# Weight-unit parts in two buffers, scores in one, and the expert stage's gate and register loads in another order

### What does this kernel compute?

```python
x = x + xattn(layernorm(x), ctx_1024)        # x 128x32x256, ctx 128x257x256, 16 heads of 16, relative bias
x = x + attn(layernorm(x))                   # per sequence: exp(keys@Wka), cumulative sums over 32 tokens, times values
x = x + moe(layernorm(x))                    # 4096 tokens, 8 experts, top 2 (sparse mixer)

# xattn, for each of 128 sequences
scores = q @ k.T + bias                      # 16 heads, 32 x 257
out = (softmax(scores) @ v) @ wo
# moe
h = silu(x @ w1[e]) * (x @ w3[e])            # 256 -> 1024
out = sum over the two chosen e of gate[e] * (h @ w2[e])
```

### Which lines change?

The high and low parts of a weight unit get two buffers each, with a store semaphore for each buffer. The biased scores go from two buffers to one. In the expert stage the gate and owner of tile t are picked in step t, not at the end of step t-1, and GpSimd reads the six register values for the weight transfers ahead of its wait for the scatter before, not after it has issued the gather.

```diff
-        sc = sb("scores_biased", [P, 2, GROUPS, S])
+        sc = sb("scores_biased", [P, GROUPS, S])
...
-        unit = split("unit", [P, 512])
+        unit = split("unit", [P, 2, 512])
...
-                    sp.dma_start(d["wsplit"][row, :, at % PCOLS:at % PCOLS + 512], unit[part][:].bitcast(F32)).then_inc(s_ust, 16)
+                    sp.dma_start(d["wsplit"][row, :, at % PCOLS:at % PCOLS + 512], unit[part][:, w % 2].bitcast(F32)).then_inc(s_ust[w % 2], 16)
...
-                pool.tensor_tensor(unit[1][:], unit_raw[:, w % 2], unit[0][:].bitcast(F32), ALU.subtract).then_inc(s_ulo, 1)
+                pool.tensor_tensor(unit[1][:, w % 2], unit_raw[:, w % 2], unit[0][:, w % 2].bitcast(F32), ALU.subtract).then_inc(s_ulo, 1)
...
-                    pool.wait_ge(s_ust, 2 * 16 * UNITS)
+                    for stored in s_ust:
+                        pool.wait_ge(stored, 16 * UNITS)
...
-                    act.activation(pr[:, n % 2, g, :], sc[:, n % 2, g, :], ACT.Exp, bias=nmax[:, n % 2, g:g + 1],
+                    act.activation(pr[:, n % 2, g, :], sc[:, g, :], ACT.Exp, bias=nmax[:, n % 2, g:g + 1],
...
-                after(act, s_ust, 2 * 16 * w)
-                act.copy(unit[0][:], unit_raw[:, w % 2]).then_inc(s_uhi, 1)
+                after(act, s_ust[w % 2], 2 * 16 * (w // 2))
+                act.copy(unit[0][:, w % 2], unit_raw[:, w % 2]).then_inc(s_uhi, 1)
...
-                    after(dve, s_exp, GROUPS * (n - 2) + g + 1)
+                    after(dve, s_exp, GROUPS * (n - 1) + g + 1)
                     alone(dve, m)
-                    dve.tensor_tensor_reduce(out=sc[:, n % 2, g, :], in0=psc[g][:, 0:S], in1=negbias[:, g, :],
+                    dve.tensor_tensor_reduce(out=sc[:, g, :], in0=psc[g][:, 0:S], in1=negbias[:, g, :],
...
+            def places(t):
+                return [(table(n + "_src", t, PARTS * E - count), table(n + "_dst", t, 2 * PARTS - count),
+                         table(n + "_some", t, 1), count) for n, count in (("part", 1), ("whole", PARTS))]
+
-            def load_next(t):
+            def load_next(t, where):
                 pool.wait_ge(s_w2, NFH * t + 1)
                 pool.wait_ge(m["s_wload"], 2 * 16 * PARTS + 32 * t)
                 alone(pool, m)
-                for n in ("part", "whole"):
-                    count = 1 if n == "part" else PARTS
-                    src, to = table(n + "_src", t, PARTS * E - count), table(n + "_dst", t, 2 * PARTS - count)
+                for src, to, some, count in where:
                     pool.dma_start(m["wbuf"][:, bass.ds(to, count), :], d["wsplit"][bass.ds(src, count)].rearrange("j p n -> p j n"),
-                                   cond=table(n + "_some", t, 1), bounds_check="skip_entire_dma").then_inc(m["s_wload"], 16)
+                                   cond=some, bounds_check="skip_entire_dma").then_inc(m["s_wload"], 16)
...
+                    where = places(t)
                     pool.wait_ge(s_own, t + 1)
                     after(pool, s_added, 16 * t)
...
-                    load_next(t)
+                    load_next(t, where)
...
                         keep_xT(t + 1, (u + 1) % 2)
+                    if not (isinstance(J, int) and J == 0 and u == 0):
+                        pick_gate(J, t, u)
                     keep_hT(t, 0)
                     gated(t, 1)
                     keep_hT(t, 1)
-                    if is_tile(t + 1):
-                        pick_gate(J + u, t + 1, (u + 1) % 2)
```

More of the change, by code:

```diff
@@ L1648, in build @@
             "s_wload": sem("expert_weights_loaded"),
-            "s_ust": sem("unit_stored"),
+            "s_ust": [sem("unit_stored0"), sem("unit_stored1")],
             "s_pad": sem("pad_row_ready"),
```

### What does the profiler show before the change?

One profiled execution on the slowest core, in us unless ns is written; L12 is line 12 of the kernel. 1 busy time (PEld: TensorE's weight loads), 2 busy tenths in 40 slices (PEclk: granted clock), 3 DMA queues, 4 the chain that ended last, 5 costly groups with the idle time before them and its releaser, 6 DMA issues. The chain is left out here.

```text
span 1991.5 us, 44543 instructions
## 1 busy us (share of the span) xinstructions
PE 1721.4 (86%) x12685; PEld 1504.0 (76%) x12686; DVE 1086.2 (55%) x3093; ACT 895.4 (45%) x2199; POOL 973.5 (49%) x1570
## 2 busy tenths in 40 slices
PE   5788888988988978978888885599999999999997
PEld 4687777767777767768767764488888888888887
DVE  4455575775775775775765676534333333343443
ACT  3565656655655656556655642122222222222222
POOL 3466657577576577586586574222222222222222
PEclk8888998988988999989988987699999999999999
DMA  5434334334335235234334224513232433324110
GB/s 160 133 108 127 112 91 125 95 117 125 95 114 135 85 113 143 86 117 132 91 113 129 97 96 176 184 44 134 75 127 70 164 104 102 132 74 159 37 43 13
DMA packets 129250, 217.93 MB, mean 109 GB/s; under 512 B 19352, under 2 KB 82382, under 8 KB 125008
## 3 DMA queue, kind: packets, MB, share of 16 engines
q1 hardware_dynamic: 114032, 139.77, 24.1%
q0 software_dynamic: 14496, 75.81, 10.6%
q10 hardware_dynamic: 576, 0.54, 0.1%
HBM read 664.24 MB, written 74.28 MB: 371 GB/s over the span
## 5 line engine op out<-in xcount | busy, mean ns | idle before, releaser
L97 PE MATMUL p<-wbuf,xT_hi 128*128 x1136 | 368.5, 406 | 1.0 <-DVE xT_lo L1576 1.0
L408 POOL TENSOR_TENSOR ctxT_lo<-ctxT_all,ctxT_hi 128x512 fp32r<-128x512 f32 x128 | 165.4, 1292 | 364.6 <-ACT ctxT_hi L791 364.4
L581 PE MATMUL ppt<-prT,v_all 128*64 128x128 f32 x2048 | 165.5, 312 | 140.8 <-ACT prT L812 140.8
L806 ACT ACTIVATE pr<-scores_biased,nmax 128x257 f32<-128x257 f32 x512 | 254.7, 502 | 51.9 <-DVE nmax L988 51.9
L581 PEld LDWEIGHTS ppt<-prT,v_all 128*64 128x64 f32 x2048 | 129.9, 156 | 163.1 <-ACT prT L812 154.2
L97 PEld LDWEIGHTS p<-wbuf,xT_hi 128*128 128x128 f32 x1136 | 205.5, 190 | 39.6 <-issue 1.4
L97 PE MATMUL p<-wbuf,xT_lo 128*128 x568 | 224.0, 394 | 0.0
L97 PE MATMUL py<-wbuf,hT_hi 128*128 x1136 | 212.4, 285 | 12.4 <-DVE hT_lo L1580 11.7
L97 PEld LDWEIGHTS py<-wbuf,hT_hi 128*128 128x128 f32 x1136 | 184.4, 191 | 31.3 <-issue 22.0
L988 DVE CUSTOM_DVE_ANT_0 scores_biased<-psc,negbias_all 128x257 f32<-128x257 f32 x512 | 188.1, 422 | 34.7 <-PE psc L556 14.5
L1479 ACT CAST hT_hi<-phT 128x512 fp32r<-128x512 f32 x142 | 83.4, 587 | 235.0 <-PE phT L1408 229.7
(11 more groups left out here) (244 smaller groups left out, 4409.5 us busy)
## 6 DMA issues: line engine op xcount, KB each, us to landing
wbuf<-split_weights POOLq DMA_DIRECT2D x71, 6144.0 KB
wbuf<-split_weights POOLq DMA_DIRECT2D x79, 1536.0 KB
ctxT_all<-in_ctxT SPq DMA_DIRECT2D x128, 256.0 KB, 2.8
unit_raw<-in_w SPq DMA_DIRECT2D x96, 256.0 KB, 3.1
split_weights<-unit_hi SPq DMA_DIRECT2D x96, 256.0 KB
split_weights<-unit_lo SPq DMA_DIRECT2D x96, 256.0 KB
xt<-xs_scratch SPq DMA_DIRECT2D x71, 132.5 KB, 2.2
stat_spread<-stat_scratch SPq DMA_DIRECT2D x56, 128.0 KB, 4.8
```

The costliest lines, as they stand in the source:

```text
L97: mm = pe.matmul(out, stationary[a], moving[b], start=(first and i == 0), stop=(last and i == len(EXACT) - 1))
L408: pool.tensor_tensor(ctxT[1][:, n % 2], raw[:, n % RING], ctxT[0][:, n % 2].bitcast(F32), ALU.subtract).then_inc(s_cl, 1)
L581: mm = pe.matmul(ppv[GD * side:GD * (side + 1), P * pair:P * (pair + 1)], v[:, n % 2, c, GD * g:GD * (g + 1)], prT[:, c, g, :], start=(c = ...
L806: act.activation(pr[:, n % 2, g, :], sc[:, n % 2, g, :], ACT.Exp, bias=nmax[:, n % 2, g:g + 1], scale=-1.0, accum_out=rsum[:, n % 2, g:g + ...
```

### What were the times without the change?

| | before |
|---|---|
| median of 3 runs | 1992.64 us (1992.34 to 2002.42) |
| the profiled execution | 1993.17 us |
| its span | 1991.5 us |
| PE busy | 1721.4 us, 86% |
| PEld busy | 1504.0 us, 76% |
| DVE busy | 1086.2 us, 55% |
| ACT busy | 895.4 us, 45% |
| POOL busy | 973.5 us, 49% |
| DMA | 217.93 MB, mean 109 GB/s |

### What was expected?

It took ScalarE's wait for unit stores, which stalls TensorE, to bound the attention stage, and TensorE, 97% busy, the expert stage: 1992.6 - 245 (stalls) + 25 (new waits) - 10 (expert stage) is about 1762 us, 8 in 10 between 1705 and 1835.

### Faster or slower?

New time over old: 0.9012, so faster.

The changed kernel takes 1799.17 us (median of 3 runs, 1794.71 to 1802.06) against 1992.64 us before. The ratio is 0.9012, with a 95% interval of 0.8961 to 0.9063.

A forecast was written before the change was run, and what follows sets the result against it.

The forecast's parts named there:

- the main mechanism: Attention stage: ScalarE stands 213 us for the previous unit's store, TensorE then waits 126.2 us; two buffers remove nearly all stalls.
- The stall's price: Attention stage: a stall costs about 4 us, idle time and slow matmuls together; 61 of them give about 245 us.
- Idle time and clock: Attention stage: after a stall TensorE's clock is lower, 0.50 from 601 to 607 us against 0.90 over the stage.
- New waits: Attention stage: some 25 us taken off the gain for waits appearing on VectorE and GpSimd, 65% and 64% busy.
- The wait for the store: Attention stage: one turnaround is about 11 us, two steps 12 to 14, so nearly all stalls go with two buffers.
- Its strongest way to the slower side: Stall moves to raw units' loads, later gates hold VectorE 0.5 us in each of 71 tiles: 2030 us; slower overall 0.02.
- One score buffer costs nothing: Attention stage: VectorE reaches the next biased scores only behind its transposed-probability copy, when all exponentials are done; no cost.
- The expert stage: TensorE 97% busy, 19.9 us of waits on VectorE; own-step gates and earlier register loads shorten GpSimd's loop, gaining 10 us.
- The picking of gates in the own step: Expert stage: with register loads ahead of the gather it shortens GpSimd's loop; the two together gain 10 us.

### Why was the prediction right, and where it was off?

The prediction was 1762 us, between 1705 and 1835; measured were 1799.17 us. The direction, the main mechanism and the range held. The sizes of three terms did not, and two of the errors offset half of the third: with the stalls' price alone wrong the sum would have been some 1820 us, so that the forecast came as close as it did is partly luck.

**The main cause.** ScalarE splits a weight unit in three steps of four (a step is one sequence of the first stage) and used to wait there for the previous unit's store to HBM: 213.1 us in 61 times. Behind it in ScalarE's list stood the copy of transposed probabilities, for which TensorE waited 126.2 us. With the unit buffers doubled (and the score buffer halved to make room) and nothing else changed, the kernel took 1827.39 us instead of 1997.97 on the same chip, ratio 0.9125. With the score buffer halved alone the ratio was 1.0001. So the second unit buffer gives 175 us of the whole change's 197 us, both by the ratios (0.0875 of 1997.97 and 0.0988 of 1992.64).

**The stall's price: mis-sized.** The prediction put one stall at 4 us and 61 of them at 245 us. Paired step by step with the changed kernel, the 63 steps that held a stall lost 2.97 us each, 186.9 us in all. How the prediction came to 4 us it did not say; the steps it named were two of 11.5 and 12.4 us with a stall and the lightest without one, 5.8 us. But steps carry different pieces of the second block and the routing: the same two steps still take 9.4 and 6.7 us in the changed kernel. The right comparison was with the mean of the steps without a stall, 7.85 us in the kernel before against 10.39 with one. That difference, 2.54 us, could be read from the trace beforehand, and it is 0.43 us below what a stall turned out to cost.

**Idle time and clock: right in kind.** The prediction counted idle time and slow matmuls together. Of the 173.4 us that the first stage lost, 112.1 are idle time of TensorE that went and 61.3 are the same 8567 matmuls in less time, the mean granted clock going from 0.90 to 0.95. In the place looked at, the clock fell behind the stall: it was 1.00 over the whole step of 12.4 us that held one, and 0.53 over the 6 us from 628 us on, just behind it. The prediction also called the clock high in the step of 5.8 us; the rows it named for that hold no clock, but the trace shows 1.00.

**New waits: somewhat over-sized.** The prediction took 25 us off for waits that would appear on the other engines. The 64 steps without a stall became 11.0 us longer in all. TensorE's wait for low queries from GpSimd rose from 2.4 to 19.2 us. With GpSimd's subtraction for each unit cut from 512 to 16 columns the changed kernel took 1763.54 us, ratio 0.8849 against 0.9012: these subtractions, with what they add to VectorE's instructions, now hold some 33 us. How much is due to either was not separated.

**The wait for the store: right.** The prediction read about 11 us from a high part to the end of the wait for its stores, and with two buffers a unit has two steps' time for that, so nearly no wait was to be left. None is left. Its strongest way to the slower side, that the stall would move to the loads of the raw units, did not come true: those waits are 15.3 us in two times, 12.1 us before.

**One score buffer costs nothing: right.** Alone it measured 1.0001 (0.9978 to 1.0023), and no wait for the exponentials appeared.

**The expert stage: under-sized, and half of its reason wrong.** The prediction gave 10 us to the gates and the registers together. The stage went from 727.0 to 701.9 us. With the register loads moved alone the kernel took 1973.68 us instead of 1997.97, ratio 0.9872, and its stage 702.8 us. Three loads of 0.6 us had stood ahead of each of two transfers, between the gather and the scatter. On average over the tiles the scatter left 2.31 us behind its sum and now leaves 0.93 us behind. The picking of gates in the own step, which the prediction counted as a gain, was 0.36% slower alone and made no difference with the registers moved (0.9014 without it, 0.9012 with it). As for the size: over the stage TensorE's two waits on VectorE went from 22.6 to 7.1 us, and its busy time fell by another 8.8 us (691.5 to 682.7) at the same 4118 matmuls. The prediction counted 10 us of the waits and no busy time.

**The sum.** By the measured sizes, from the span of the kernel before, 1991.5 - 186.9 + 11.0 - 25.1 = 1790.5 us, near the changed kernel's span of 1793.0. The prediction's sum had 58 us too much for the stalls, and too little on the other terms: it took off 14 us too much for new waits and gave the expert stage 15 us too little.

### What carries over to other kernels?

A wait in the middle of an engine's list costs what stands behind it in the list: look for an engine that waits on a store into HBM while another waits for its next output, and give the stored tile a second buffer, if need be from a tile whose second buffer the order of the lists already makes useless. To price such a stall, compare the mean of all steps with it to the mean of those without, not one step with the lightest; here that gave 2.54 us a stall, where 2.97 us were measured. Register loads belong ahead of a wait, not between the gather and the scatter of a loop through HBM. And moving a stall from one place of a list to another is no gain.

### What did the runs show of the hardware?

Some of VectorE's instructions are longer while GpSimd has more to do. The instruction list of VectorE in the first stage, from 100 us on (line, operation, shapes, count | busy us, mean ns | idle us before), in the changed kernel, where GpSimd subtracts 512 columns for each unit's low part:

```profile
L1072 DVE TENSOR_TENSOR keys<-keys,cum 128x512 f32<-128x512 f32 (+1 forms) x18 | 15.2, 846 | 0.0
L1150 DVE TENSOR_TENSOR carry<-rank_parts,carry 128x8 f32<-128x8 f32 x32 | 14.9, 465 | 1.1
L1021 DVE TENSOR_SCALAR nmean<-mv 128x4 f32<-128x4 f32 (+1 forms) x18 | 11.1, 615 | 0.6
```

and in the same kernel with these subtractions cut to 16 columns:

```profile
L1074 DVE TENSOR_TENSOR keys<-keys,cum 128x512 f32<-128x512 f32 (+1 forms) x18 | 11.8, 653 | 0.0
...
L1152 DVE TENSOR_TENSOR carry<-rank_parts,carry 128x8 f32<-128x8 f32 x32 | 8.6, 270 | 1.1
...
L1023 DVE TENSOR_SCALAR nmean<-mv 128x4 f32<-128x4 f32 (+1 forms) x18 | 4.0, 221 | 0.6
```

VectorE's busy time in the stage fell from 753.68 to 717.77 us, in the same 2279 instructions. A negation of four columns took 615 ns on average beside the full subtractions on GpSimd, and 221 ns beside the short ones. The costliest instructions that read PSUM did not change (the key subtraction 677 and 676 ns). The Trainium skill, "SBUF — State Buffer", Who interferes with whom, says that VectorE and GpSimd share a pair of SBUF ports under an exclusive lock, and that a VectorE instruction with two SBUF inputs contends with a GpSimd instruction that reads SBUF. The traces agree with it for the two instructions above with two SBUF operands, 846 against 653 ns and 465 against 270 ns. The negation has one SBUF input, and what lengthened it was not looked at further. The port itself was not tried by a run of its own: the cut also shifted which instructions of the two engines run at the same time.
